# Moving early products, shortening a routing chain, and splitting the last state products into three f32r passes

**Profile.** How to read it: one execution, slowest core, us unless ns; L and a number is a source line. 1 busy time by engine, 2 the same in 40 slices (tenths; PEclk the granted TensorE clock), 3 DMA queues, 4 the chain that set the end, 5 groups by cost and what they waited for, 6 DMA issues and landing times.

```text
span 803.1 us, 17128 instructions
## 1 busy us (share of the span) xinstructions
PE 772.3 (96%) x5399; PEld 690.4 (86%) x5399; DVE 520.3 (65%) x1091; ACT 376.2 (47%) x665; POOL 462.5 (58%) x474
## 2 busy tenths in 40 slices
PE   2999989999999999999999999999999999999897
PEld 1554448999999999999999899999999999998786
DVE  6878985665768667655866664556556764552666
ACT  3894244454455435444544554445455654442530
POOL 4640837687576856856684677476547866554000
PEclk9999999999999999999999999999999999999999
DMA  9989904444565535434554644363547554953994
GB/s 293 320 257 333 177 14 133 113 73 68 102 169 108 101 54 132 70 61 102 136 94 104 149 71 77 48 138 66 98 81 187 99 127 88 315 92 38 303 372 166
DMA packets 101842, 111.02 MB, mean 138 GB/s; under 512 B 15634, under 2 KB 89236, under 8 KB 101748
## 3 DMA queue, kind: packets, MB, share of 16 engines
q0 software_dynamic: 25920, 35.54, 27.3%
q1 hardware_dynamic: 50032, 50.34, 19.9%
q10 hardware_dynamic: 25796, 24.20, 10.5%
HBM read 66.61 MB, written 43.45 MB: 137 GB/s over the span
## 4 chain that ended last, share of the span: by engine, by line
PE 85%; DVE 8%; DMA 2%; issue 2%; ACT 1%; POOL 1%; ACTq 0%; DVEq 0%; POOLq 0%; SPq 0%
PE bank L1489 15%; PE bank L1490 15%; PE bank L1491 15%; PE bank L1515 14%; PE bank L1516 7%; PE bank L1620 6%; PE bank L1478 3%; PE bank L1391 3%; DVE xnT L1071 2%; PE bank L1355 2%; DVE stats L937 1%; PE bank L1367 1%; DVE xnT L1083 1%; PE bank L1541 1%; PE bank L1542 1%
## 5 line engine op out<-in xcount | busy, mean ns | idle before, releaser
L594 POOL DMA_INDIRECT y_rows<-y_sb,token_at x128 | 214.4, 1675 | 151.2 <-DVE y_sb L1189 80.8
L1489 PE MATMUL bank<-xh,W_sb 128*128 128x256 f32 x1008 | 283.0, 281 | 0.4 <-DVE hl L1182 0.3
L1490 PE MATMUL bank<-xh,W_sb 128*128 128x256 f32 x1008 | 281.8, 280 | 0.0
L1491 PE MATMUL bank<-xl,W_sb 128*128 128x256 f32 x1008 | 281.7, 279 | 0.0
L1489 PEld LDWEIGHTS bank<-xh,W_sb 128*128 128x128 f32 x1008 | 189.2, 188 | 2.5 <-issue 0.5
L1515 PE MATMUL bank<-W_sb,hh 128*128 128x512 f32 x512 | 188.9, 408 | 0.8 <-DVE y_sb L1189 0.8
L1490 PEld LDWEIGHTS bank<-xh,W_sb 128*128 128x128 f32 x1008 | 189.4, 188 | 0.0
L1491 PEld LDWEIGHTS bank<-xl,W_sb 128*128 128x128 f32 x1008 | 188.9, 187 | 0.0
L1177 DVE TENSOR_TENSOR hbuf<-hbuf,bank 128x512 f32<-128x512 f32 x128 | 87.5, 686 | 152.5 <-PE bank L1491 131.8
L585 POOL DMA_INDIRECT xg<-xn_rows,token_at x128 | 144.1, 1126 | 37.5 <-issue 19.2
L1516 PE MATMUL bank<-W_sb,hl 128*128 128x256 f32 x512 | 143.9, 281 | 0.0
(11 more groups left out here) (258 smaller groups left out, 944.4 us busy)
## 6 DMA issues: line engine op xcount, KB each, us to landing
x_late<-L_attn_x SPq DMA_DIRECT2D x24, 512.0 KB, 8.8
raw<-L_ffn_W ACTq DMA_DIRECT2D x24, 512.0 KB
odd_raw<-L_ffn_W ACTq DMA_DIRECT2D x21, 512.0 KB
xn_rows<-h_sb SPq DMA_DIRECT2D x16, 512.0 KB, 6.0
y_rows<-xnT SPq DMA_DIRECT2D x4, 2048.0 KB, 15.9
yy<-y_rows SPq DMA_DIRECT2D x16, 512.0 KB, 9.2
out<-x_late SPq DMA_DIRECT2D x11, 512.0 KB, 6.6
x_kept<-L_attn_x SPq DMA_DIRECT2D x4, 512.0 KB, 6.9
```

Source lines behind the costliest of these rows:

```text
L594: return eng.indirect_dma_start(out=y_rows, out_offset=rows, in_=y, in_offset=None, bounds_check=T + TW - 1, oob_is_err=True, compute_op=A ...
L1489: eng.matmul(part, high, x_h, start=k == 0, stop=False)
L1490: eng.matmul(part, low, x_h, start=False, stop=False)
L1491: last = eng.matmul(part, high, x_l, start=False, stop=k == KD - 1)
```

**Timings so far.**

| what | value |
| --- | --- |
| time, median of 3 runs | 803.26 us (801.57 to 803.85) |
| profiled execution | 804.85 us, span 803.1 us, mean granted clock 0.995 |
| busy: PE, DVE, ACT, Pool | 96%, 65%, 47%, 58% |
| 20 to 40 us: PE, DVE, ACT, Pool busy | 19.02, 16.63, 16.85, 13.84 us |
| 80 to 100 us: PE, DVE busy | 18.05, 19.66 us |
| 760 to 770 us: PE, DVE, ACT, Pool busy | 10.00, 8.43, 6.29, 0.00 us |
| DMA, 750 to 780 us | 348 to 385 GB/s |
| chain that ended last | PE 85%, DVE 8%, DMA 2%, issue 2% |

**Task.**

```python
xn  = layernorm(x)                                  # x: [8, 1024, 256]
B_x = einsum('btd,nd->btn', xn, B_w) + B_b           # N_STATE = 256
h_t = sigmoid(log_A) * h_{t-1} + B_x_t               # scan over time
s   = einsum('btn,dn->btd', h, C_w) + C_b
logits = xn @ Wr + br                                # 8 experts
w, e   = top_k(logits, 2);  w = softmax(w)
y   = sum over the two experts of w * ((silu(xn @ W1[e]) * (xn @ W3[e])) @ W2[e])   # I = 512
out = x + s * silu(y)
```

**Patch.** Six edits. The first chunk's B halves go behind the transposes of chunks 0 and 1, and the other early halves are placed anew; the transposes of the logits come earlier. Three of four operations on the routing weights go to Pool. The edges' split into low and high parts is done in the same five operations as that of the slots. DVE holds its first weight subtraction until Pool has issued the first gather (`first_asked`), and counts later. The last chunk's second B half goes behind the first transposes of gathered rows. For chunks 4 to 15 `states_out` takes three f32r passes: ACT rounds the states to a high part (stored where the states of the chunk four before lay), Pool subtracts it to get the low part in place, and C is split the same way by ACT and DVE. The first chunk of `y_rows` is loaded and put through silu in two halves.

```diff
-BX_BESIDE = (2, 3, 5, 6, 7, 9, 10, 11)
+BX_BESIDE = (0, 1, 3, 5, 6, 7, 9, 11)
+BX_KEPT_AT = (3, 4, 5, 7, 8, 9, 11, 13)
...
+        with ExitStack() as split:
+            h_high = sb("h_high", [P, BATCH * KN * SEQ], f32r, split)
+        with ExitStack() as split:
+            h_low = sb("h_low", [P, BATCH * KN * SEQ], f32r, split)
         h_sb = sb("h_sb", [P, BATCH * KN * SEQ], f32)
...
+        SPLIT_FROM = len(S_BANKS)
+
+        def split_home(c):
+
+            home = c - SPLIT_FROM
+            return h_half(home // 2 * 2, home % 2, h_high)
...
SyncE
+                if c == 0:
+                    eng.dma_start(yy_c[:, 0:2, :], y_c[:, 0:2, :]).then_inc(y_first_half, 16)
+                    eng.dma_start(yy_c[:, 2:4, :], y_c[:, 2:4, :]).then_inc(y_loaded[c], 16)
...
GpSimd
+            w1, w2 = weights[:, :, 0], weights[:, :, 1]
+            eng.wait_ge(ratio_ready, 1)
+            eng.tensor_scalar(w1, w2, 1.0, None, ALU.add).then_inc(ratio_more, 1)
+            eng.wait_ge(ratio_inverse, 1)
+            link(eng.tensor_tensor(w2, w2, w1, ALU.mult))
+            eng.tensor_tensor(w2, w2, w1, ALU.subtract).then_inc(weights_ready, 1)
...
             for i in range(XG_RING):
                 gather(i)
+                if i == 0:
+                    eng.sem_inc(first_asked, 1)
...
+            for c in range(SPLIT_FROM, CHUNKS):
+                eng.wait_ge(hs_high, c - SPLIT_FROM + 1)
+                eng.tensor_tensor(h_half(c // 2 * 2, c % 2, h_low), h_half(c // 2 * 2, c % 2), split_home(c).bitcast(f32),
+                                  ALU.subtract).then_inc(hs_low, 1)
...
ScalarE
+            def split(c):
+
+                eng.wait_ge(s_psum, 2 * (c - SPLIT_FROM) + 2)
+                eng.activation(split_home(c), h_half(c // 2 * 2, c % 2), ACT.Copy).then_inc(hs_high, 1)
+
+            eng.wait_ge(CwT_ready, 1)
+            eng.activation(CwT_high[:, :], CwT[:, :], ACT.Copy).then_inc(CwT_high_ready, 1)
+            for c in range(SPLIT_FROM, 2 * SPLIT_FROM - 1):
+                split(c)
             for c in range(CHUNKS):
...
+                if c >= SPLIT_FROM + 1 and c % 2:
+                    split((c - SPLIT_FROM - 1) // 2 + 2 * SPLIT_FROM)
+            for c in range((CHUNKS - SPLIT_FROM - 2) // 2 + 2 * SPLIT_FROM + 1, CHUNKS):
+                split(c)
...
VectorE
-            link(eng.tensor_scalar(w1, w2, 1.0, None, ALU.add))
-            link(eng.reciprocal(w1, w1))
-            link(eng.tensor_tensor(w2, w2, w1, ALU.mult))
-            eng.tensor_tensor(w2, w2, w1, ALU.subtract).then_inc(weights_ready, 1)
             eng.wait_ge(rank_psum, 2)
...
+            eng.wait_ge(ratio_more, 1)
+            eng.reciprocal(weights[:, :, 0], weights[:, :, 0]).then_inc(ratio_inverse, 1)
...
-            halves(slot, slot_i, part_i, slot_lo, slot_hi)
-            eng.wait_ge(edges_psum, 1)
-            link(eng.tensor_copy(edge, ps_edges[:, :].rearrange("p (g c) -> p g c", g=4)[:, :, 0]))
-            halves(edge, edge_i, edge_part, edge_lo, edge_hi)
+            halves(slot_ends, slot_i, part_i, slot_ends_lo, slot_ends_hi)
...
+            eng.wait_ge(first_asked, 1)
             for n in range(2):
                 eng.wait_ge(w_high[n], 1)
                 low(n)
...
+            eng.wait_ge(CwT_high_ready, 1)
+            eng.tensor_tensor(CwT_low[:, :], CwT[:, :], CwT_high[:, :].bitcast(f32), ALU.subtract).then_inc(CwT_low_ready, 1)
...
TensorE
-            bx_half(BX_EARLY - 1, 0)
+            bx_half(BX_EARLY - 1, 0, ks=(0,))
             router(CHUNKS // 4 - 1)
+            bx_half(BX_EARLY - 1, 0, ks=(1,))
+            transpose_logits(CHUNKS // 4 - 1)
             bx_half(BX_EARLY - 1, 1)
-            transpose_logits(CHUNKS // 4 - 1)
...
             transpose_x(0, 32)
-            eng.wait_ge(bx_ready, 2 * CHUNKS)
+            bx_half(CHUNKS - 1, 1)
+            eng.wait_ge(bx_ready, 2 * CHUNKS - 2)
...
states_out
+                if c >= SPLIT_FROM:
+                    if c == SPLIT_FROM:
+                        eng.wait_ge(CwT_low_ready, 1)
+                    eng.wait_ge(hs_low, c - SPLIT_FROM + 1)
...
                         for m in range(KN):
-                            last = eng.matmul(o, h_g[:, m, t * P:(t + 1) * P], CwT[:, m * D:(m + 1) * D],
-                                              start=False, stop=(t + 1) * D == at + cols and m == KN - 1)
+                            of = slice(m * D, (m + 1) * D)
+                            if c < SPLIT_FROM:
+                                last = eng.matmul(o, h_g[:, m, tokens], CwT[:, of], start=False, stop=ends and m == KN - 1)
+                            else:
+                                high, low = split_home(c)[:, m, tokens], h_half(c // 2 * 2, c % 2, h_low)[:, m, tokens]
+                                eng.matmul(o, high, CwT_high[:, of], start=False, stop=False)
+                                eng.matmul(o, high, CwT_low[:, of], start=False, stop=False)
+                                last = eng.matmul(o, low, CwT_high[:, of], start=False, stop=ends and m == KN - 1)
```

More of the change, by code:

```diff
@@ L146, in build @@
             CwT = sb("CwT", [P, KN * D], f32, tail)
-            pad_to_weights = sb("pad_to_weights", [P, W_COLS - 2 * KN * D - 3 * D - P], f32, tail)
+            CwT_high = sb("CwT_high", [P, KN * D], f32r, tail)
+            CwT_low = sb("CwT_low", [P, KN * D], f32r, tail)
+            pad_to_weights = sb("pad_to_weights", [P, W_COLS - 4 * KN * D - 3 * D - P], f32, tail)
             yy = sb("yy", [P, CHUNKS, CT * D], f32, tail)
@@ L219, in build @@
         rank_desc = late(E)
-        slot = tab[3][:, 2 * SLOT_TILES:2 * SLOT_TILES + PAIRS]
-        slot_lo, slot_hi = late(PAIRS // 2, bf16), late(PAIRS // 2, bf16)
+        ENDS = PAIRS + 4
+        slot_ends = tab[3][:, 2 * SLOT_TILES:2 * SLOT_TILES + ENDS]
+        slot_ends_lo, slot_ends_hi = late(ENDS // 2, bf16), late(ENDS // 2, bf16)
+        slot, edge = slot_ends[:, 0:PAIRS], slot_ends[:, PAIRS:ENDS]
+        slot_lo, edge_lo = slot_ends_lo[:, 0:PAIRS], slot_ends_lo[:, PAIRS:ENDS]
+        slot_hi, edge_hi = slot_ends_hi[:, 0:PAIRS], slot_ends_hi[:, PAIRS:ENDS]
         m1, m2 = late(TILES), late(TILES)
@@ L226, in build @@
         total_i = late(E, i32)
-        edge, edge_lo, edge_hi = late(4), late(2, bf16), late(2, bf16)
-        edge_i, edge_part = late(4, i32), late(4, i32)
         logitsT = late(2 * CW)
@@ L246, in build @@
         t0_i, t1_i = wide[6].bitcast(i32), wide[7].bitcast(i32)
-        slot_i, part_i = t0_i[:, 0:PAIRS], t1_i[:, 0:PAIRS]
+        slot_i, part_i = t0_i[:, 0:ENDS], t1_i[:, 0:ENDS]
+        assert ENDS <= SLOT_TILES
         EXT = PAIR_TILES + 4
@@ L285, in build @@
         onehot_ready, onehot_used, table_psum, tables_ready = sem("onehot_ready"), sem("onehot_used"), sem("table_psum"), sem("tables_ready")
-        pairs_ready, plan_ready, odd_plan_ready, counts_ready = sem("pairs_ready"), sem("plan_ready"), sem("odd_plan_ready"), sem("counts_ready")
+        pairs_ready, plan_ready, odd_plan_ready, counts_ready, first_asked = sem("pairs_ready"), sem("plan_ready"), sem("odd_plan_ready"), sem("counts_ready"), sem("first_asked")
+        ratio_more, ratio_inverse = sem("ratio_more"), sem("ratio_inverse")
         odd_raw_loaded, odd_w_high, odd_w_low = sem("odd_raw_loaded"), sem("odd_w_high"), sem("odd_w_low")
@@ L306, in build, with h_half @@
         y_loaded = [sem(f"y_loaded{c}") for c in range(CHUNKS)]
+        y_first_half = sem("y_first_half")
         s_psum = sem("s_psum")
+        CwT_high_ready, CwT_low_ready = sem("CwT_high_ready"), sem("CwT_low_ready")
+        hs_high, hs_low = sem("hs_high"), sem("hs_low")
         g_ready, u_ready, out_ready = sem("g_ready"), sem("u_ready"), sem("out_ready")
         out_stored = sem("out_stored")
-        def h_half(g0, q):
-            return h_sb[:, bass.ds(g0 * SEQ, KN * SEQ)].rearrange("p (m s) -> p m s", m=KN)[:, :, q * CW:(q + 1) * CW]
+        def h_half(g0, q, of=h_sb):
+            return of[:, bass.ds(g0 * SEQ, KN * SEQ)].rearrange("p (m s) -> p m s", m=KN)[:, :, q * CW:(q + 1) * CW]
+        SPLIT_FROM = len(S_BANKS)
+        def split_home(c):
+            home = c - SPLIT_FROM
+            return h_half(home // 2 * 2, home % 2, h_high)
         def wait_apart(eng, semaphore, value):
@@ L393, in _ @@
             for c in range(CHUNKS):
-                eng.dma_start(yy[:, c, :].rearrange("p (t d) -> p t d", t=CT), y_v[:, c * CT:(c + 1) * CT, :]).then_inc(y_loaded[c], 16)
+                yy_c, y_c = yy[:, c, :].rearrange("p (t d) -> p t d", t=CT), y_v[:, c * CT:(c + 1) * CT, :]
+                if c == 0:
+                    eng.dma_start(yy_c[:, 0:2, :], y_c[:, 0:2, :]).then_inc(y_first_half, 16)
+                    eng.dma_start(yy_c[:, 2:4, :], y_c[:, 2:4, :]).then_inc(y_loaded[c], 16)
+                else:
+                    eng.dma_start(yy_c, y_c).then_inc(y_loaded[c], 16)
             for c in range(CHUNKS - 1):
@@ L701, in _ @@
             for c in range(1, CHUNKS):
```

(91 more changed lines are left out.)

**Effect.** About level: a run takes 0.26% less time than it did.

The changed kernel took 801.12 us (median of 6 runs, 799.47 to 802.25) against 803.56 us for the one before beside it: ratio 0.9974, 95% interval 0.9962 to 0.9986. It is faster, by about 2.1 us, where 12 had been forecast. The profiled executions, 804.85 and 800.81 us with spans of 803.1 and 799.0, are a little further apart than the medians, so the trace places the time and the ratio sizes it.

What follows compares the result with a forecast made beforehand. PE was taken to set the pace, except in DVE's routing chain, with DMA close behind PE in the tail. Gains of 7.8 us (head) and 5 us (tail) sum to 12.8, less a little for waits: 791 us, range 786 to 797.5.

Steps and rivals of the forecast that it cites:

- this encounter: Tail: Pool's 1024-column subtractions, estimated at 2 to 4 us, meet DVE's 0.68 us additions with both inputs in SBUF.
- the tail's savings of 8 us: Tail: 7 us from shorter products plus 1 us from the split first load, counted as 5 us after deductions.
- the bound by DMA: Tail: about 17 MB must pass at 350 to 385 GB/s, leaving no more than some 9 us gain in all.
- its slower kernel: Tail: Pool needs over 5.5 us a subtraction, PE waits for twelve chunks, tail grows 18 us; 813 us, chance slower 0.03.
- the halved first load: Tail: splitting the first load saves 1 us.
- The saving of the products: Tail: twelve f32r products take 1.44 us against 1.73 for four f32 ones; 24 bank halves save 7 us.
- The first chunk's B halves before 21 us: Head: moved into PE's gaps, they free up to 5 us of PE; DVE had 2.47 to gain; counted 3 us.
- Three weight operations off DVE: Head, routing: moving three of four weight operations to Pool leaves the reciprocal and saves 0.8 us.
- The merged splits: Head, routing: the edge splits, five operations of 0.18 us with waits, merge into the slots' and save 1.0 us.
- DVE held back for the first gather: Head: first Pool copy and gather, 1.21 and 1.90 us, go in about half without DVE's subtraction; 2 us saved.
- The last B half behind the transposes: Head's end: the B half moved behind the first transposes keeps PE from slowing, worth about 1 us.

**Why the prediction was wrong.**

The forecast was 791 us, of which 7.8 us of gain in the head and 5 us in the tail. Measured were 801.12 us, against 803.56 for the kernel before. The head gave 5.6 us; the tail, instead of giving 5, took 1.5 us more than before by the trace.

**The main cause.** Pool's subtractions of 1024 columns held up DVE, which then set the end of the tail. DVE's additions of x, with both inputs in SBUF, wait until a subtraction of 2.4 to 2.6 us has ended: eight of Pool's twelve subtractions met one, and these eight additions took 2.26 to 2.85 us instead of 0.68, 13.7 us more in all. With the subtraction cut to 64 columns, and the third pass reading the high parts in place of the low ones, the kernel took 790.1 us, a ratio to the kernel before of 0.9826 against 0.9974 for the change: 11.9 us less. With plain products and no low parts it took 795.3 us. So the part of the change meant for the tail's products cost 6.4 us beside leaving it out.

The Trainium skill's page "SBUF — State Buffer" (section "Who interferes with whom") describes this: a DVE instruction with two SBUF inputs contends with a GpSimd instruction that reads SBUF, by an exclusive lock. This case's traces agree, with 2.31 us for an addition of 0.68 behind a subtraction, 1.27 us behind a copy, and 0.67 us for the multiplication whose second input is in PSUM.

**The step that failed** was the weighing of this encounter. The prediction named it and took off too little: from the tail's savings of 8 us it took 3, for this and for the bound by DMA together, where the subtractions alone cost 11.9 us. It asked whether Pool would deliver in time for PE (its slower kernel needed over 5.5 us a subtraction). Pool did deliver in time, at 2.4 to 2.6 us: PE's weight loads waited 0.7 us in all for it. The question was what DVE loses in each meeting: it had been busy for 8.43 of the 10 us from 760 on before, and every second operation of it has two SBUF inputs. The sum could have been made beforehand: if an addition stands for up to one subtraction, estimated at 2 to 4 us, twelve of them can come to 24 us and more, where DVE had about 1.6 us to spare in those 10. The head's smaller gain alone would have left the time inside the forecast range of 786 to 797.5 us. That the kernel with the small subtraction, at 790.1 us, came beside the forecast of 791 is chance: the head gave 2.2 us less than forecast, the halved first load 2.4 us more.

**The saving of the products** was mis-sized too, though less: 7 us by 24 halves at 0.3 us. With the hold-up gone the passes brought 5.2 us against plain products (795.3 to 790.1 us). DVE was then busy for all of the 20 us from 750 to 770; what took the rest was not tried.

**The bound by DMA**, at most some 9 us for the tail as a whole, was right in size: with the small subtraction the tail was 50.2 us against 59.2, 9.0 us shorter, at 348 to 385 GB/s from 750 to 780 us. That DMA was what held it there is not shown: PE and DVE were busy for 10.00 of 10 us from 760 to 770 too.

**The halved first load** was put at 1 us and gave 3.4: with plain products in the tail, as before, the time from that load to the end was 55.8 us instead of 59.2. PE then stopped for 0.47 us instead of 2.27, so that its granted clock stayed at 1.00, the 2.4 GHz level; before, it was 0.60 on the mean from 749.8 to 753.4 us, with the first eight products of that stretch at 3.26 us instead of 1.89. The term left out was the slow stretch behind the wait.

**The head, term by term.** The first chunk's B halves before 21 us: put at 3 us, gave 4.9 at the third group of logits (56.57 to 51.70 us). I took DVE's idle time of 2.47 us as the limit, but ACT takes the root of a chunk's variances behind keeping the transposes of the one before, and so PE's lead moved DVE's own work forward too: its last scaling ended at 50.01 us instead of 54.10. That this coupling is what did it follows from the order of the program and was not tried alone. Three weight operations off DVE: put at 0.8 us, gave nothing. The 4.87 us of lead at the logits were 4.68 us behind the scans and the reciprocal: DVE then stood for 2.13 us on the rank product,

```profile
65.51 1.18 DVE L1091 TENSOR_TENSOR_SCAN scratch<-h_sb,bank 128x64 f32<-128x64 f32 x6 [2.13 <-PE bank L1470]
```

which PE makes behind its B products. The merged splits: put at 1.0 us, gave 1.1 (4.68 to 5.81 us of lead). DVE held back for the first gather: put at 2 us, gave 0.8 (5.84 to 6.66). The copy fell from 1.21 to 0.19 us as forecast, but DVE was let go once the first gather was issued and not once its descriptors were made: its subtraction began at 108.61 us, before the second gather of the pair, which then took 1.91 us, as in this timeline of the kernel after:

```profile
107.50 0.19 POOL L615 COPY token_at<-token_idx 128x2 int32 x1 [9.56 <-DVE token_idx L1168]
...
108.34 1.26 POOL L617 DMA_INDIRECT xg<-xn_rows,token_at  x1 [0.65 <-POOL token_at L615]
...
108.61 2.36 DVE L1173 TENSOR_TENSOR W_sb<-raw,W_sb 128x1024 fp32r<-128x1024 f32 x2 [1.07 <-POOLq L655]
...
109.90 1.91 POOL L617 DMA_INDIRECT xg<-xn_rows,token_at  x1 [0.30 <-issue]
```

The last B half behind the transposes, meant to keep PE from slowing: put at 1 us, and the lead shrank from 6.66 us at those transposes to 5.79 at the third pair tile's. PE slowed all the same: its granted clock was 0.75 from 113.6 to 116.1 us and 0.50 from 116.1 to 118.2, and it took 2.79 us for the moved half's four products, which take 1.72 at full clock. The chain of waits of the kernel after names the way (start us, us, what):

```profile
117.14 0.29 ACT h_sb L737
...
122.00 1.09 ACT hbuf L819 x2
123.09 0.50 ACT xh L813
...
123.61 0.70 DVE xl L1196
...
124.45 0.35 PE bank L1555
```

ACT stood 2.18 us until the moved B half was ready to be kept, came to its weight loads and first silus later for it, and so the second tile's high part, DVE's low part and PE's product, which waited 0.61 us, were late. Before, PE did not wait there. In all 5.6 us were left of the 7.8.

**What to carry to other kernels.**

Work given to Pool is not free for a busy DVE: list which of DVE's operations have two SBUF inputs, and price each meeting at up to the length of Pool's instruction, not at a share of bandwidth. Here DVE doing the work itself (796.3 us) beat the helper (about 801.7 by the ratio), and plain f32 products, which need no such work, were as fast as the better of the two (795.3). When a stage gets shorter products, ask first which engine is the next to have no idle time; here it had 16% left.

**What the runs showed of the hardware.**

- For 1024 columns of f32 in and f32r out, Pool's subtraction took 2.40 us in the shortest rows, its copy 1.04, and the same subtraction on DVE 1.23. The Trainium skill's page "GPSIMD Engine Reference" (section "4.1 Engine selection") has GpSimd about twice as slow for two inputs; 2.40 against 1.23 agrees.
- A Pool copy with one SBUF input holds up a DVE addition with two as well (1.27 us for 0.68), and a DVE multiplication with one input in PSUM is not held up by the subtraction either (0.67 us).
- A semaphore that Pool's sequencer raises behind an indirect DMA rose before the pair's second gather had begun (DVE released at 108.61 us, that gather from 109.90 to 111.81), so here it did not keep DVE away from that gather.
